# A convolution and a scan put into one block, with the scan's loads and buffers moved

**Profiler page.** How to read it: one execution, slowest core, us unless ns; L and a number is a source line. 1 busy time by engine, 2 the same in 40 slices (tenths; PEclk the granted TensorE clock), 3 DMA queues, 4 the chain that set the end, 5 groups by cost and what they waited for, 6 DMA issues and landing times. The chain is left out here.

```text
span 1782.9 us, 31944 instructions
## 1 busy us (share of the span) xinstructions
PE 1617.7 (91%) x8898; PEld 955.5 (54%) x8898; DVE 1376.6 (77%) x4024; ACT 1261.7 (71%) x2838; POOL 1301.9 (73%) x926
## 2 busy tenths in 40 slices
PE   0089999999999999999999999999999998599974
PEld 0034455555555555555555555555555555488874
DVE  7789988777877787878787878887876565588864
ACT  4466787777777777777777777768675555599874
POOL 5678898887878787878887878787888311058556
PEclk9999999999999999999999999999999999699987
DMA  3012223332222233322222222223222322989998
GB/s 142 24 60 83 92 80 110 99 105 100 95 95 95 97 97 103 98 97 95 96 95 97 95 95 95 95 72 119 72 73 70 97 87 84 374 337 406 430 414 329
DMA packets 94977, 240.65 MB, mean 135 GB/s; under 512 B 5712, under 2 KB 72016, under 8 KB 88400
## 3 DMA queue, kind: packets, MB, share of 16 engines
q1 hardware_dynamic: 94800, 238.57, 37.2%
HBM read 137.89 MB, written 100.66 MB: 134 GB/s over the span
## 5 line engine op out<-in xcount | busy, mean ns | idle before, releaser
L2486 PE MATMUL bank<-arena,Uh 128*128 128x512 f16 x1728 | 548.3, 386 | 9.3 <-DVE bank L1573 4.9
L2486 PE MATMUL bank<-H,Uh 128*128 128x512 f16 x864 | 331.4, 384 | 5.8 <-ACT arena L765 3.3
L2486 PE MATMUL bank<-arena,Ul 128*128 128x512 f16 x864 | 333.1, 386 | 0.0
L2486 PE MATMUL bank<-H,Ul 128*128 128x512 f16 x864 | 331.3, 383 | 0.0
L2486 PE MATMUL bank<-L,Uh 128*128 128x512 f16 x864 | 331.3, 383 | 0.0
L2486 PEld LDWEIGHTS bank<-arena,Uh 128*128 128x128 f16 x1728 | 170.0, 98 | 209.1 <-issue 12.2
L714 ACT ACTIVATE arena<-arena,nm_x,rk_x 128x128 int16<-128x128 f32 x512 | 203.6, 482 | 45.3 <-DVE nm_x L1524 40.5
L3343 PE MATMUL zp<-y_w,vt 128*128 128x128 f32 x1152 | 203.4, 328 | 34.4 <-ACT y_w L3243 16.0
L3226 POOL TENSOR_TENSOR arena<-arena,y_w 128x2048 f32<-128x2048 f32 x32 | 144.9, 4544 | 118.6 <-ACT y_w L3243 113.0
L542 POOL TENSOR_TENSOR arena<-arena 128x1024 f32<-128x1024 f32 x64 | 151.4, 2367 | 98.8 <-ACT arena L804 98.8
L3243 ACT ACTIVATE y_w<-z,shift 128x128 f32<-128x128 f32 x576 | 193.1, 395 | 38.6 <-DVE z L3271 21.2
(11 more groups left out here) (118 smaller groups left out, 3248.5 us busy)
## 6 DMA issues: line engine op xcount, KB each, us to landing
arena<-in_x_tok SPq DMA_DIRECT2D x64, 512.0 KB, 3.3
arena<-in_x SPq DMA_DIRECT2D x64, 512.0 KB, 5.1
t_scratch<-arena SPq DMA_DIRECT2D x64, 512.0 KB, 3.8
wx_scratch<-arena SPq DMA_DIRECT2D x64, 512.0 KB, 3.0
arena<-t_scratch SPq DMA_DIRECT2D x16, 2048.0 KB, 14.8
out<-arena SPq DMA_DIRECT2D x16, 2048.0 KB, 18.8
wx_w<-wx_scratch SPq DMA_DIRECT2D x6, 2048.0 KB, 18.5
arena<-wx_scratch SPq DMA_DIRECT2D x6, 2048.0 KB, 15.2
```

What stands on the lines that cost most here:

```text
L2486: ins = nc.tensor.matmul(by_k(bank[u.pair(k)][:, :]), weights[:, c, g, tap, :], data, start=first and n == 0, stop=n == 3 * TAPS - 1, skip ...
```

**Old kernel.**

| | us |
|---|---|
| median of 3 runs | 1781.86 (1781.68 to 1783.03) |
| profiled execution, own time | 1785.13 |
| its span | 1782.9 |
| PE busy | 1617.7 (91%) |
| DVE / ACT / POOL busy | 1376.6 / 1261.7 / 1301.9 |

**Computes.**

```python
# x: (16, 128, 64, 64)
x = x + conv_ref(_ln_c(x), g_pos, g_neg, bias, input_factor, output_factor)   # 3x3, quantised, cubic, three sets of weights
t = _to_tokens(x)                       # (16, 4096, 128)
t = t + ffn_ref(_ln_t(t), W, V, gamma, beta)
...
def ffn_ref(x, W, V, gamma, beta):
    Wx = einsum('bti,hi->bth', x, W)
    # batch statistics over ALL tokens, so nothing of the scan starts before the last Wx
    Wx = (flat - mean) * rsqrt(var + 1e-5) * gamma + beta
    def step(yt, wx_t):
        yt = sigmoid(wx_t + yt @ V.T)
        return (yt, yt)
    _, ys = scan(step, zeros, Wx over tokens)   # 4096 steps per image
```

**Change tried.** Phase 2 becomes a class `Scan` whose parts for each engine are called at the end of phase 1's, in the same block, with the same PSUM banks. W x slots 2 and 3 and the two y windows now lie in a buffer `side`, on top of the planes H1, L1 and the weights Uh, Ul. Seven loads instead of four are issued in phase 1 (kept 0 and 1, W x 0 to 3, t 0), at other places among the stores. The order of the last ten units is made anew on every engine; the stores of W x come one unit earlier in it. The scan's arithmetic, its windows and their order stay.

```diff
-           [("wx", 0, 0, "wx", 0), ("wx", 0, 1, "wx", 1)]
+           [("wx", 0, n, "wx", n) for n in range(RING)] + [("t", 0, 0, "t", 0)]
+BESIDE_FROM = 2 * WARM
...
+        self.side = stack.enter_context(nc.sbuf_tensor("side", [CH, 4 * SLOT], mybir.dt.float32))
+        beside = [self.side[:, n * SLOT:(n + 1) * SLOT].rearrange("c (b j k) -> c b j k", b=IMAGES, j=WIN) for n in range(2)]
+        self.y = self.side[:, 2 * SLOT:4 * SLOT].rearrange("c (s b j k) -> c s b j k", s=2, b=IMAGES, j=WIN)
...
-        H1 = sb("H1", [CH, 2, COMPS, QUADS, KP], f16)
-        L1 = sb("L1", [CH, 2, COMPS, QUADS, KP], f16)
+        H1 = parts(beside(PARTS // 2))
+        L1 = parts(beside(PARTS // 2))
...
+        scan = Scan(nc, ctx, out, windows, affine, banks)
         block = ctx.enter_context(nc.Block())
...
                 store(u, h, "wx", wx_buf, "wx_stored")
-                if u.is_(UNITS - 2) and h == 1:
-                    prefetch(0)
-                    prefetch(1)
-                if u.is_(UNITS - 1) and h == 0:
-                    prefetch(2)
-                    prefetch(3)
...
+                if n == BESIDE_FROM:
+                    for name in ("M2_done", "M4_done", "m0_done", "m5_done"):
+                        sp.wait_ge(s[name], SETS * UNITS)
                 what, slab, u, bufs, slot = PREFETCH[n]
+                if what == "t":
+                    sp.wait_ge(s["scaled"], SLABS)
...
             store_t(Unit(29), 1)
-            store_wx(Unit(28), 1)
+            store_wx(Unit(29), 0)
+            store_wx(Unit(29), 1)
+            prefetch(0)
+            prefetch(1)
+            prefetch(2)
+            prefetch(3)
             store_t(Unit(30), 0)
             store_t(Unit(30), 1)
-            store_wx(Unit(29), 0)
-            store_wx(Unit(29), 1)
+            store_wx(Unit(30), 0)
+            store_wx(Unit(30), 1)
+            prefetch(4)
+            prefetch(5)
+            prefetch(6)
             store_t(Unit(31), 0)
-            store_wx(Unit(30), 0)
             store_t(Unit(31), 1)
-            store_wx(Unit(30), 1)
             store_wx(Unit(31), 0)
             store_wx(Unit(31), 1)

             for h in range(2):
                 sp.wait_ge(s[f"t_stored{h}"], 16 * UNITS)
                 sp.wait_ge(s[f"wx_stored{h}"], 16 * UNITS)
+            scan.last_image(sp)
+
+            sp.wait_ge(s["wT_ready"], 2 * SLABS)
+            sp.wait_ge(s["bn_ready"], 2 * SLABS)
+            scan.sync(sp)
...
+            for name in ("M2_done", "M4_done", "m0_done", "m5_done"):
+                dve.wait_ge(s[name], SETS * UNITS)
+            scan.vector(dve)
...
-        @block.tensor
-        def _(pe):
+        def tensor(pe):
             pe.wait_ge(affine.v_loaded, 16)
+            pe.wait_ge(affine.affine_ready, 1)
             pe.wait_ge(start_ready, 1)
```

More of the change, by code:

```diff
@@ L143, in phase1, with beside @@
         wn = carve(2 * 4 * CH).rearrange("c (t k n) -> c t k n", t=2, k=4)
-        H1 = sb("H1", [CH, 2, COMPS, QUADS, KP], f16)
-        L1 = sb("L1", [CH, 2, COMPS, QUADS, KP], f16)
+        side_taken = [0]
+        def beside(n):
+            side_taken[0] += n
+            return windows.side[:, side_taken[0] - n:side_taken[0]].bitcast(f16)
+        H1 = parts(beside(PARTS // 2))
+        L1 = parts(beside(PARTS // 2))
         H, L = [H0, H1], [L0, L1]
-        Uh = sb("Uh", [CH, COMPS, SETS, TAPS, CH], f16)
-        Ul = sb("Ul", [CH, COMPS, SETS, TAPS, CH], f16)
+        Uh, Ul = [beside(COMPS * GSLAB // 2).rearrange("c (m i t o) -> c m i t o", m=COMPS, i=SETS, t=TAPS)
+                  for _ in range(2)]
         ident = sb("ident", [CH, CH])
@@ L691, in _ @@
             residual(Unit(31), 1)
+            scan.gpsimd(pool)
         @block.scalar
@@ L1122, in _ @@
[L1122 to L1127, removed]
+            std_t(Unit(23), 0, 1)
+            w_normalise(Unit(23), 0, 0)
+            round_y3(Unit(24), 0)
+            std_t(Unit(23), 1, 0)
+            copy_wx(Unit(23), 0, 0)
+            w_normalise(Unit(23), 0, 1)
+            copy_sum(Unit(24), 2)
+            copy_m3(Unit(24), 2)
@@ new lines, in _ @@
+            round_y12(Unit(24), 1)
+            w_normalise(Unit(23), 1, 0)
+            std_t(Unit(23), 1, 1)
+            round_y0(Unit(24), 1)
+            copy_wx(Unit(23), 0, 1)
+            high(Unit(27), 0, "34")
+            w_normalise(Unit(23), 1, 1)
+            round_y12(Unit(24), 2)
+            copy_wx(Unit(23), 1, 0)
+            copy_m1(Unit(25), 0)
+            std_x(Unit(29), 1)
+            high(Unit(27), 0, "12")
+            round_y0(Unit(24), 2)
+            copy_wx(Unit(23), 1, 1)
@@ L1139, in _ @@
[L1139 to L1143, removed]
+            scale_out(Unit(24), 1)
+            copy_m1(Unit(25), 1)
+            square(Unit(28), 0)
+            normalise(Unit(29), 0)
+            copy_sum(Unit(25), 1)
+            copy_m3(Unit(25), 1)
+            round_y0(Unit(25), 0)
+            round_y12(Unit(25), 0)
+            round_y3(Unit(25), 0)
+            high(Unit(27), 1, "05")
@@ L1269, in _ @@
+            std_t(Unit(26), 1, 0)
             w_normalise(Unit(26), 1, 0)
             copy_wx(Unit(26), 0, 0)
+            round_y12(Unit(27), 2)
+            round_y3(Unit(27), 1)
+            std_t(Unit(26), 1, 1)
+            round_y3(Unit(27), 2)
+            w_normalise(Unit(26), 1, 1)
+            copy_wx(Unit(26), 0, 1)
+            high(Unit(30), 0, "12")
+            round_y0(Unit(27), 1)
+            high(Unit(30), 0, "34")
+            high(Unit(30), 0, "05")
+            copy_wx(Unit(26), 1, 0)
@@ L1271, in _ @@
+            square(Unit(31), 0)
+            round_y0(Unit(27), 2)
+            copy_m3(Unit(28), 0)
+            copy_wx(Unit(26), 1, 1)
+            scale_out(Unit(27), 0)
+            scale_out(Unit(27), 1)
+            copy_m3(Unit(28), 1)
+            copy_m1(Unit(28), 0)
+            copy_sum(Unit(28), 0)
             copy_m1(Unit(28), 1)
-            scale_out(Unit(27), 1)
+            square(Unit(31), 1)
             round_y12(Unit(28), 0)
+            high(Unit(30), 1, "12")
+            high(Unit(30), 1, "34")
@@ new lines, in _ @@
+            round_y12(Unit(29), 2)
+            round_y0(Unit(29), 2)
+            copy_wx(Unit(28), 0, 1)
+            round_y3(Unit(29), 2)
+            copy_wx(Unit(28), 1, 0)
+            std_t(Unit(28), 1, 1)
+            w_normalise(Unit(28), 1, 1)
+            scale_out(Unit(29), 0)
+            scale_out(Unit(29), 1)
+            copy_wx(Unit(28), 1, 1)
+            copy_m1(Unit(30), 0)
+            copy_m3(Unit(30), 0)
+            std_t(Unit(29), 0, 0)
+            w_normalise(Unit(29), 0, 0)
@@ L1353, in _ @@
+            copy_m3(Unit(30), 1)
+            copy_sum(Unit(30), 0)
+            std_t(Unit(29), 0, 1)
+            w_normalise(Unit(29), 0, 1)
+            copy_m1(Unit(30), 1)
+            copy_wx(Unit(29), 0, 0)
+            std_t(Unit(29), 1, 0)
+            round_y12(Unit(30), 0)
+            w_normalise(Unit(29), 1, 0)
+            copy_sum(Unit(30), 1)
+            copy_wx(Unit(29), 0, 1)
+            std_t(Unit(29), 1, 1)
             round_y0(Unit(30), 0)
+            copy_wx(Unit(29), 1, 0)
@@ L1429, in _ @@
             nc.scalar.activation(affine.unused[:, :], affine.eps[:, 0:1], ACT.Sigmoid)
+            scan.scalar(act)
         @block.vector
@@ new lines, in _ @@
+            stats_t(Unit(23), 1, 0)
+            reciprocal_t(Unit(23), 0, 1)
+            await_stats_t(Unit(23), 1, 0)
+            means_t(Unit(23), 1, 0)
+            write_w0(Unit(24), 1)
+            reciprocal_t(Unit(23), 1, 0)
+            difference_34(Unit(24), 1)
+            bn_tile(Unit(23), 0, 0)
+            write_y2(Unit(24), 1)
+            write_y1(Unit(24), 1)
+            stats_x(Unit(29), 1)
+            stats_t(Unit(23), 1, 1)
+            write_y2(Unit(24), 2)
+            await_stats_t(Unit(23), 1, 1)
@@ L2032, in _ @@
+            means_t(Unit(23), 1, 1)
+            write_w3(Unit(24), 1)
+            reciprocal_t(Unit(23), 1, 1)
+            difference_34(Unit(24), 2)
+            difference_12(Unit(24), 2)
+            bn_tile(Unit(23), 0, 1)
+            write_y1(Unit(24), 2)
+            write_w0(Unit(24), 2)
             await_stats_x(Unit(29), 1)
             means_x(Unit(29), 1)
-            reciprocal_t(Unit(23), 0, 1)
+            write_w3(Unit(24), 2)
+            bn_tile(Unit(23), 1, 0)
+            adc_clip(Unit(24), 0)
@@ new lines, in _ @@
+            write_y1(Unit(26), 1)
+            stats_t(Unit(25), 0, 0)
+            adc_clip(Unit(26), 0)
+            await_stats_t(Unit(25), 0, 0)
+            means_t(Unit(25), 0, 0)
+            write_w0(Unit(26), 1)
+            reciprocal_t(Unit(25), 0, 0)
+            stats_t(Unit(25), 0, 1)
+            write_w3(Unit(26), 1)
+            await_stats_t(Unit(25), 0, 1)
+            means_t(Unit(25), 0, 1)
+            difference_12(Unit(26), 2)
+            reciprocal_t(Unit(25), 0, 1)
+            dac(Unit(30), 0)
@@ L2169, in _ @@
```

(204 more changed lines are left out.)

1290 lines of the change are left out of this document (524 added, 766 removed).

**Outcome.** Run time stayed within half a per cent, down by 0.22%.

| | before | changed |
|---|---|---|
| median of 20 runs each, on the same chips | 1783.09 us | 1779.32 us |
| ratio changed / before (95% interval) | | 0.9978 (0.9971 to 0.9984) |
| span of the profiled execution | 1782.9 us | 1776.0 us |

The change takes 3.8 us off, 0.22%: a real gain, and under a third of the 12.7 us that were forecast. The two profiled executions differ by 6.9 us, more than the medians, so steps are compared inside the traces and totals by the medians.

What follows compares the result with a forecast made beforehand. The scan's late-starting transfers were taken to set the end. First z was to move from 1542.2 to 1529.5 us, a gain of 12.7, so 1781.9 - 12.7 = 1769.2 us, range 1762 to 1777.

Steps and rivals of the forecast that it cites:

- the transfers of the scan set the end, and move as a block with its first z: Scan to kernel end: late-starting transfers set the end; everything from first z on moves together, 37.2 us before window 0's issue.
- The forecast's 192 us of transfers: From the issue at 1579.49 us: 38 transfers left, 79.7 MB at 416 GB/s, taking 192 us, to 1771.
- the last store of W x, stuck behind loads, kept the scan waiting: Between shift (1531.2 us) and first z (1542.25): store issued behind four loads, next issue 13.9 us later; changed, lands in few microseconds.
- three more loads in hand buy nothing: Early scan loads: more in hand gain nothing by themselves, as the 38 transfers remain and still wait for window 0.
- the last statistics come 4 us earlier: Tail of the convolution: W x of units 29 and 30 moves out; last statistics at 1522.5 us, shift at 1527.
- The way that was named as the strongest to the other side: Last ten units: new order makes TensorE wait, three loads hold last stores back; 15 us together, about 1785; slower 0.06.

**Why the prediction was partly wrong.**

**The outcome and its cause.** The kernel became 3.8 us faster (1783.09 to 1779.32 us) because the scan's first z (the sum with which its first step starts) comes 3.9 us earlier, and all that follows is paced from there. Times of single steps are counted here from one store of t that all traces share, well before the changed part, called the common store. Two things act against each other. The time from the shift to the first z fell from 11.0 to 2.0 us, mostly since no load lies in front of the last W x store any more; the missing block change is the small rest. But the shift, the last value of the batch statistics, on which the scan depends, became ready 5.0 us later, because the new order of the last ten units puts W x work of earlier units ahead of the last product of the convolution.

**That the transfers of the scan set the end, and move as a block with its first z: right.** From first z to the first reload of a W x slot it was 37.2 us before and 37.3 after. From that reload on the DMA engines were full for 182.5 us before and 179.7 after (share 1.00, at 408 and 413 GB/s), and in every kernel measured the end came 236.7 to 240.7 us after the first z. The forecast's 192 us of transfers, which ended at 1771, are the larger part of the 203.4 us that it took from the reload to the end of the span at 1782.9; the rest was not in the sum, and as it belongs to the block that moves, the gain doesn't depend on it. The kernel's time followed the first z, though not one for one: with z 10.2 us later (three loads put in front of the last store) it took about 7.3 us more, with z 9.2 us earlier (the old order kept, in one block) about 7.1 less.

**That the last store of W x, stuck behind loads, kept the scan waiting: right.** SyncE waited 12.9 us for it before, 2.5 after. Moving the two loads in front of it in the kernel before to the scan's start, and nothing else, took the time from 1783.32 to 1776.67 us (ratio 0.9966), at least as much as the whole change brought. Putting three loads in front of it in the changed kernel made the store wait 17.5 us and the kernel take 1791.14 us against 1783.24. The Trainium skill says in "DMA: Bandwidth & Descriptors", under "Queues, rings and completion order", that each DMA engine takes the descriptors of one ring in their order; the trace agrees, a 512 KB store issued at 1529.1 us after three 2 MB loads having landed at 1547.1, behind the last of them (about 1546), and not ahead of them. How the 9.0 us between shift and z divide can be read from the moment at which SyncE got past its wait for the last store. In the kernel before that was 8.0 us after the shift, with 3.0 us more to the first z; in the changed kernel the store had landed 2.6 us before the shift was ready, and z followed the shift by 2.0 us. So about 8 us go with the store. The one block is worth about 1: from the landed store to z it took 2.9 to 3.9 us in three kernels with two blocks, and 2.2 us in the one kernel with one block whose z waited for its store.

**That three more loads in hand buy nothing: right.** With four early loads instead of seven the first z and the first reload stayed within 0.7 us, and the kernel took 1778.33 us against 1783.24 for the kernel before. In the changed kernel the DMA engines were all but idle from 1560 to 1570 us (2 GB/s), so the three loads fitted in after the scan's start as well. The same page of the Trainium skill advises, under "Rules for kernel authors", to issue a DMA early and wait on it late; this trace shows when that brings something and when it harms: here the three early loads only moved work out of time in which the DMA engines were otherwise idle, and placed in front of a store that the scan waited for they made the first z 14 us later (410.4 us after the common store instead of 396.3).

**That the last statistics come 4 us earlier: wrong, and this is the step that failed.** The shift came 5.0 us later (394.2 us after the common store instead of 389.2). The prediction took the W x work of units 29 and 30 out of the tail, and put it nowhere: its price ahead of the last product stands at nothing, without a reason. TensorE was full up to the last product, so the work pushed that product back. The windows that end with the last product and with the last statistics, before and then after (length, PE busy, PEclk, DMA share, GB/s), show the exchange:

```profile
1450.00:1496.20 46.20, 46.20 (x248) 1.00 0.21 69
1496.20:1526.50 30.30, 17.83 (x112) 0.84 0.60 217
```
```profile
1450.00:1507.40 57.40, 57.35 (x292) 1.00 0.52 202
1507.40:1531.30 23.90, 10.23 (x64) 0.85 0.83 313
```

In the tail TensorE works 7.6 us less (17.83 to 10.23), and the tail is 6.4 us shorter. The last product ends 11.5 us later. What this is made of shows from the common store to the last product, in the kernel before, then with the new order alone in two blocks, then in the changed kernel:

```profile
1142.02:1496.16 354.14, 350.32 (x1904) 1.00 0.26 84
```
```profile
1138.75:1502.67 363.92, 356.79 (x1948) 1.00 0.27 93
```
```profile
1141.77:1507.35 365.58, 358.43 (x1948) 1.00 0.31 107
```

The same 44 matmuls more are in both kernels with the new order: 6.5 us of work. The idle time rises from 3.8 to 7.1 us: 3.3 us of new waits. The last 1.6 us are the changed kernel's alone, a stretch at a lower clock (below). Before, TensorE did this work where it had nothing else to do, while VectorE, ScalarE and GpSimd rounded and added the last unit. After, it stands still there for 6.0 us:

```profile
1497.28 10.07 PE L2515 MATMUL bank<-side 128*128 128x512 f16 x45
1513.38 0.88 PE L2487 MATMUL bank<-ident,arena 128*128 128x128 f32 x3 [6.03 <-issue]
```

Two runs show that the order is the cause. The new order alone, in two blocks with the old buffers, moved the last product back by 9.8 us and the shift by 4.3, and took 1785.47 us against 1783.24. The changed kernel with the old order, its early loads spread between the stores, had the shift 5.3 us earlier than the changed kernel and took 1773.79 us against 1783.32 for the kernel before. That run also had three early loads instead of seven; with four instead of seven, in the new order, the shift stayed where it was (394.2).

**The sum.** Forecast: shift -4.2 us, from there to z -8.5, together -12.7. Measured: shift +5.0, from there to z -9.0, together about -4, and -3.8 us in the medians. The range, 1762 to 1777 us, missed 1779.32. The way that was named as the strongest to the other side, the new order making TensorE wait, is close to what happened, but the waits (3.3 us) were the smaller part, the moved work (6.5 us) the larger, and the three loads held back no store that mattered. Its 15 us on top of 1769.2 make 1784, not quite the 1785 that it named.

**What the new order makes room for** was not seen either. The early loads read the W x of unit 29, so they can't go before it is stored. With the old order and four loads issued together right behind that store, ScalarE stood 7.95 us before a buffer that waited for its store, and the kernel took 1781.40 us against 1783.24. With the new order all seven went early without such a wait. Three early loads, spread between the stores in the old order, did without that room.

**What to carry to other kernels.**

Work taken out of a tail goes somewhere: add its time on the engine that is full until the tail begins, and ask whether the tail had idle time that hid it. Ahead of a point at which stores have to land, count what lies in the same queue in front of the last one; a load that isn't needed yet belongs behind it, even if that means issuing it later. More loads in hand bring nothing where the queue would otherwise run idle before they are needed: here three loads more or fewer left the first z within 0.1 us.

**What the runs showed of the hardware.**

Work that is still outstanding in a queue can hold up the issuing engine too: with four loads of 2 MB and two stores issued in the 7 us before, the issue of a 512 KB store, 0.37 us at the same place in the kernel before, took 12.11 us.

After a short idle time of TensorE (1.95 us) inside the convolution, its granted clock fell for a few microseconds in the changed kernel: part of the stretch went at the lower of its two levels, 1.2 GHz instead of 2.4. In the kernel before it stayed at full speed after a 2.3 us wait in the same phase. An equal order of products doesn't settle it: with the old order in one block, after a wait of 2.3 us at the same product, the window from 1250 to 1255 us has 0.66 in one kernel and 1.00 in another. The stretch with the dip (length, PE busy, PEclk, DMA share, GB/s), in the changed kernel:

```profile
1265.00:1270.00 5.00, 3.05 (x12) 0.81 0.76 279
1270.00:1275.00 5.00, 5.00 (x23) 0.85 0.02 5
```

It costs under 2 us (1.6 us by the windows above). Such a dip was there in four of the six experiments, in one block and in two, in the old order and in the new one, and absent in the other two and in the kernel before. So it isn't tied to the change. Between two kernels with the same order of products, one with the dip and one without, the last product ended 355.6 and 354.1 us after the common store, which gives 1.5 us for it. What decides on it stays open.
